# Edge stage of a graph layer: the sums of six pairs kept in PSUM for two node blocks, integer source indices

## What was changed

The source indices are stored in memory as integers, and the GpSimd conversion goes. The six pairs of a half step sum into one PSUM area of 512 columns, the first block's 256 and the next block's 256; a matmul of zeros clears it at the first pair. Each pair's place is the difference of two block numbers that TensorE loads into registers. VectorE adds both blocks to the node table once in a half step. The item table gives every block at least five pairs, so that six pairs never touch three blocks, and the node table gets one more block at its end.

```diff
-        agg = agg_room.enter_context(nc.sbuf_tensor("agg", [P, NT * D], F32))[:, :]
+        agg_all = agg_room.enter_context(nc.sbuf_tensor("agg", [P, (NT + 1) * D], F32))[:, :]
+        agg = agg_all[:, 0:NT * D]
...
-                c(dve.tensor_scalar(of_block[:, 0:1], pairs_i[:, :], 2.0, None, ALU.mult))
+                c(dve.tensor_scalar(of_block[:, 0:1], pairs_i[:, :], float(PAIRS - 1), 2.0, ALU.max, ALU.mult))
...
-                    for m in range(3):
+                    dve.tensor_copy(meta_out[:, :, 0, :].bitcast(I32),
+                                    meta_ps[:, 0, 0:CH].rearrange("p (h u) -> p h u", u=U))
+                    for m in range(1, 3):
...
-                        if not isinstance(half, int):
-                            sp.wait_ge(src_ready, half - 1)
-                        sp.dma_start(src_in[:, h, :], meta_cols[ds(half, 1), :, 0:U].rearrange("a p m -> (a p) m")) \
+                        done(sp, kv_made, (h, half - 2, PAIRS - 1))
+                        sp.dma_start(src_i[:, h, :],
+                                     meta_cols[ds(half, 1), :, 0:U].rearrange("a p m -> (a p) m").bitcast(I32)) \
                             .then_inc(src_landed[h], 16)
...
-                    done(sp, added, (h, half - 2, PAIRS - 1))
+                    if not isinstance(half, int):
+                        sp.wait_ge(added, half - 1)
...
                     pool.wait_ge(src_landed[h], landed(h, half))
-                    pool.sem_inc(gate_pool, 1)
-                    pool.tensor_copy(src_i[:, h, :], src_in[:, h, :]).then_inc(src_ready, 1)
-                    pool.wait_ge(src_ready, half + 1)
                     pool.sem_inc(gate_pool, 1)
...
+                        if p == 0:
+                            slot_free(pe, added, half)
+                            pe.matmul(agg_ps[:, :], zeros_r[:, :], w_hi[:, :], start=True, stop=False)
+                        first, b = (pe.value_load(blocks_in[0:1, h, u:u + 1], min_val=0, max_val=NT - 1)
+                                 for u in (0, 2 * p))
                         done(pe, onehot_made, at)
                         done(pe, kv_made, at)
-                        done(pe, added, before(h, half, p, 1))
                         for k in range(2):
-                            mm = pe.matmul(agg_ps[:, 0:D], onehot[:, p % 3, k, :], kv_in[:, 2 * p + k, D:2 * D],
-                                           start=(k == 0), stop=(k == 1))
+                            mm = pe.matmul(agg_ps[:, ds(nc.s_assert_within(b - first, 0, 1) * D, D)], onehot[:, p % 3, k, :],
+                                           kv_in[:, 2 * p + k, D:2 * D], start=False,
+                                           stop=(p == PAIRS - 1 and k == 1))
...
-                    if exists(half):
-                        if p == 0:
-                            dve.wait_ge(blocks_landed[h], landed(h, half))
-                            dve.sem_inc(gate_dve, 1)
-                        b = dve.value_load(blocks_in[0:1, h, 2 * p:2 * p + 1], min_val=0, max_val=NT - 1)
+                    if exists(half) and p == PAIRS - 1:
+                        dve.wait_ge(blocks_landed[h], landed(h, half))
+                        dve.sem_inc(gate_dve, 1)
+                        b0 = dve.value_load(blocks_in[0:1, h, 0:1], min_val=0, max_val=NT - 1)
                         done(dve, sum_made, at)
-                        done(dve, added, before(h, half, p, 1))
-                        dve.tensor_tensor(agg[:, ds(b * D, D)], agg[:, ds(b * D, D)], agg_ps[:, 0:D],
-                                          ALU.add).then_inc(added[p % 3], 1)
+                        slot_free(dve, added, half)
+                        two = agg_all[:, ds(b0 * D, 2 * D)]
+                        dve.tensor_tensor(two, two, agg_ps[:, :], ALU.add).then_inc(added, 1)
```

More of the change, by code:

```diff
@@ L531, in _ @@
                           allow_small_or_imprecise_dtypes=True).then_inc(s_iota, 1)
-                c(pool.memset(agg, 0.0))
+                c(pool.memset(agg_all, 0.0))
                 pool.wait_ge(s_count, 1)
@@ L700, in build_program @@
             ones_r = sb("ones_r", [P, P], F32R)
+            zeros_r = sb("zeros_r", [P, P], F32R)
             ea_in = sb("ea_in", [P, PAIRS, P])
@@ L703, in build_program @@
             ea_lo = sb("ea_lo", [P, PAIRS, P], F32R)
-            src_in = sb("src_in", [P, 2, U])
             meta_in = sb("meta_in", [P, 2, 2, U])
@@ L734, in build_program @@
             src_landed = [sem(f"src_landed{h}") for h in range(2)]
-            src_ready = sem("src_ready")
             gate_pool = sem("gate_pool3")
@@ L758, in build_program @@
             sum_made = each("sum_made")
-            added = each("added")
+            added = sem("added")
             block = s3.enter_context(nc.Block())
@@ L986, in _ @@
             def _(dve):
+                dve.memset(zeros_r[:, :].bitcast(F32), 0.0)
                 dve.memset(b_in, 0.0).then_inc(s_blank, 1)
```

## The program it belongs to

```python
q = x_norm @ Wq.T + bq;  k = x_norm @ Wk.T + bk;  v = x_norm @ Wv.T + bv     # 256 wide
dk = silu(edge_attr @ Wdk.T + bdk);  dv = silu(edge_attr @ Wdv.T + bdv)      # edge_attr: 64 wide
attn = sum(q[dst] * k[src] * dk, axis=1)
attn = silu(attn) * cosine_cutoff(edge_weight)
msg = v[src] * dv * attn[:, None]
agg = segment_sum(msg, dst, num_segments=6250)
out = x + agg @ Wo.T + bo
```

## Where the time went without the edit

| | |
|---|---|
| median of 3 runs | 2851.72 us (2850.86 to 2857.41) |
| profiled execution, its time | 2852.73 us |
| profiled execution, its span | 2850.8 us |
| TensorE busy | 2157.4 us (76%) |
| VectorE busy | 1924.3 us (68%) |
| ScalarE busy | 1394.5 us (49%) |
| GpSimd busy | 1424.1 us (50%) |
| edge stage | 432 pairs in 72 half steps |

### One profiled run, no edit

How to read it: one execution, slowest core, us unless ns; L and a number is a source line. 1 busy time by engine, 2 the same in 40 slices (tenths; PEclk the granted TensorE clock), 3 DMA queues, 4 the chain that set the end, 5 groups by cost and what they waited for, 6 DMA issues and landing times. The chain is left out here.

```text
span 2850.8 us, 62585 instructions
## 1 busy us (share of the span) xinstructions
PE 2157.4 (76%) x13532; PEld 1677.9 (59%) x13533; DVE 1924.3 (68%) x5181; ACT 1394.5 (49%) x2624; POOL 1424.1 (50%) x1573
## 2 busy tenths in 40 slices
PE   3930029999999999999999998810499999999900
PEld 2830016666666666666666666710499999999900
DVE  5542239999999999999999996440144444444433
ACT  1610026666666666666666662422254444544510
POOL 1431137777777777777777764047201222021066
PEclk9975569999999999999999999655699999999955
DMA  3420037777777777777777762532212222111144
GB/s 136 169 84 18 19 95 222 220 218 221 219 221 218 220 218 218 220 220 218 220 216 219 221 183 96 247 115 101 88 46 71 66 70 70 44 66 44 44 129 145
DMA packets 292015, 418.74 MB, mean 147 GB/s; under 512 B 77339, under 2 KB 216233, under 8 KB 291862
## 3 DMA queue, kind: packets, MB, share of 16 engines
q0 software_dynamic: 82560, 266.31, 31.1%
q1 hardware_dynamic: 202374, 145.74, 17.2%
q10 hardware_dynamic: 7056, 6.43, 0.6%
HBM read 346.58 MB, written 71.73 MB: 147 GB/s over the span
## 5 line engine op out<-in xcount | busy, mean ns | idle before, releaser
L861 POOL DMA_INDIRECT kv_in<-kv_table,src_i x864 | 832.4, 963 | 287.5 <-issue 177.8
L1003 DVE TENSOR_TENSOR kv_in<-kv_in,dkv 128x1024 f32<-128x1024 f32 x432 | 523.0, 1211 | 12.4 <-ACT dkv L903 12.3
L967 PE MATMUL agg_ps<-kv_in,onehot 128*128 128x256 f32 x1728 | 476.9, 398 | 47.8 <-DVE agg L1044 35.6
L903 ACT ACTIVATE dkv<-dkv 128x1024 f32<-128x1024 f32 x432 | 435.1, 1007 | 68.1 <-PE dkv L941 56.2
L967 PEld LDWEIGHTS agg_ps<-kv_in,onehot 128*128 128x128 f32 x1728 | 292.9, 189 | 138.8 <-issue 105.2
L1665 DVE TENSOR_TENSOR h_lo<-h,h_hi 128x512 fp32r<-128x512 f32 x212 | 195.9, 929 | 214.0 <-ACT h_hi L1636 214.0
L1031 DVE CUSTOM_DVE_ANT_0 kv_in<-kv_in,q_ps 128x256 f32<-128x256 f32 x864 | 324.0, 410 | 2.7 <-PE q_ps L957 2.7
L1632 ACT ACTIVATE h<-h_ps,b_cols 128x256 f32<-128x256 f32 x424 | 176.1, 466 | 300.9 <-PE h_ps L1584 300.9
L1021 DVE TENSOR_SCALAR onehot<-iota_free,meta_in,factor 128x128 f32<-128x128 f32 x864 | 280.6, 366 | 0.2
L956 PE MATMUL q_ps<-q_hi,onehot_t 128*128 x864 | 270.1, 334 | 12.2 <-issue 11.2
L1597 PE MATMUL y_ps<-w_hi,h_hi 128*128 128x256 f32 x848 | 245.0, 289 | 30.0 <-DVE h_lo L1665 30.0
(11 more groups left out here) (235 smaller groups left out, 4671.1 us busy)
## 6 DMA issues: line engine op xcount, KB each, us to landing
rel_in<-rel_rows SPq DMA_DIRECT2D x216, 128.0 KB
ea_in<-in_edge_attr_t SPq DMA_DIRECT2D x864, 32.0 KB
slot_x<-zero SPq DMA_DIRECT2D x16, 896.0 KB, 12.8
xs<-slot_x SPq DMA_DIRECT2D x55, 256.0 KB, 2.7
kv_in<-kv_table,src_i POOLq DMA_INDIRECT x864
slot_y<-y SPq DMA_DIRECT2D x53, 256.0 KB
kv_table<-kv_out SPq DMA_DIRECT2D x49, 256.0 KB
w_raw<-in_w POOLq DMA_DIRECT2D x12, 1024.0 KB
```

What stands on the lines that cost most here:

```text
L861: pool.indirect_dma_start(kv_in[:, u, :], None, kv_table, bass.IndirectOffsetOnAxis(ap=src_i[:, h, u:u + 1], axis=0)) \
L903: act.activation(dkv[:, p % 3, :, :], dkv[:, p % 3, :, :], ACT.Silu).then_inc(dkv_silu[p % 3], 1)
L967: mm = pe.matmul(agg_ps[:, 0:D], onehot[:, p % 3, k, :], kv_in[:, 2 * p + k, D:2 * D], start=(k == 0), stop=(k == 1))
L1003: dve.tensor_tensor(kv, kv, dkv[:, p % 3, :, :], ALU.mult).then_inc(kv_made[p % 3], 1)
```

## Forecast, written ahead of the run

TensorE was taken to bound the edge stage at 17.6 us a half step against 18.0; 0.4 us in 72 half steps, about 30 us, gave 2822 us, range 2775 to 2880.

## Measured

New time over old: 1.0786, so slower.

The changed kernel takes 3077.28 us (median of 4 runs, 3073.48 to 3082.29) against 2852.32 us before: a ratio of 1.0786, 95% interval [1.0765, 1.0808], 225 us slower. The whole difference lies in the edge stage: its sums run from 418 to 1712 us of the span before and from 417 to 1941 us after, 229 us longer. There are 1728 sums matmuls, four to a pair, and so 432 pairs in 72 half steps as before; the rule of five pairs a block added none.

The account below looks back on a forecast made before the run.

Parts of the forecast that it names:

- The step that failed: TensorE, before each pair's sums: the queue hides most of two register loads behind the q matmuls; no time given them.
- The way to a slower kernel that the prediction named: TensorE's register loads unhidden, 0.38 us a pair: 3.31 us a pair, 2985 us; half gives about 2905; slower 0.26.
- the waits for the addition: TensorE, edge stage: five of six waits for an addition go, of 10.4 us in 400.
- The conversion: GpSimd, edge stage: conversion and the wait behind it go, giving 0.9 us a half step and leaving 16.9 us.
- the additions: VectorE: six of 0.415 us become one of at most 0.83; 1.7 us a half step go, leaving about 16.2.
- TensorE's 17.6 us: Edge stage, longest path per half step: 17.3 us of busy time plus an estimated 0.3 for the zeroing matmul.
- The other case that the prediction gave: Edge stage: if TensorE's records overlap, GpSimd's 16.9 us a half step binds, some 75 us faster, 2775 us.

## Afterwards

### Why the prediction was wrong

The forecast was 2822 us, 1% faster, and the kernel took 3077.28 us, 7.9% slower.

**The main cause.** TensorE's instruction queue became the limit of the edge stage. Each pair's sums need two numbers from memory in registers, a subtraction and range checks to find their place in PSUM; the queue spends 1.2 us of records a pair on it. An ordinary pair went from 3.0 to 3.33 us, and the first pair of each half step of six to 4.42: 0.33 x 432 and 1.1 x 72 are some 220 of the 225 us that were lost. With this register work taken out, and all the rest of the change kept, the kernel took 2787.28 us, a ratio of 0.979 [0.9773, 0.9806] to the kernel before; with the register work alone put into the kernel before, it took 3010.73 us, 1.0575 [1.0558, 1.0593]. What is left of the change without it is faster than the kernel before, so no other part can be the main cause.

**The step that failed.** The prediction said "I expect the queue to hide most of them behind the q matmuls". "Them" are the two register loads before each pair's sums, and the prediction's sum of times gave them none. It was argued from the place of the loads, not from the queue's time. The q matmuls (they pick the q rows, and stand just ahead of the sums) last about 0.7 us; the register work takes 1.8 us from the first load to the first sum (1002.3 to 1004.13 us in one ordinary pair). The queue does run ahead of the array: there it starts the first load 0.7 us before the q matmuls, which stand ahead of the load in the program, begin (1002.98). That hides part of it: an ordinary pair became 0.33 us longer than before, and 0.45 us longer than the 2.88 us that a pair took, on average, with the register work taken out. The Trainium skill says under "Perfetto Trace Analysis", Sequencer Loop, that a sequencer pushes engine instructions into a queue and starts control instructions in its own microcode; the trace agrees, with a load that starts 0.7 us before matmuls that precede it in the program.

**The way to a slower kernel that the prediction named was nearly right.** It was that the register loads are not hidden. As their price it took 0.38 us a pair, the idle time before the q matmuls, where one register load already stood in the kernel before, and it gave 3.31 us a pair and 2985 us in all. An ordinary pair did take 3.33 us. That it came so near is in part luck: the 3.31 were 2.93 + 0.38, and the runs show 2.88 + 0.45. It lacked a second term: at the first pair of a half step the queue stands at the wait for the addition, the loads come behind it in order, and nothing runs ahead. That pair took 4.42 us, 1.1 us more than the others. With the loads moved ahead of that wait the kernel took 3003.93 us, 1.0551 in place of 1.0786, about 67 us less. The prediction counted the waits for the addition only as something that goes (five of six). What stands in order behind the sixth cost 1.1 us a half step, more than all six waits had (10.4 us in 400, or 0.47 us a half step).

**The conversion was worth more, the additions less than said.** The prediction gave the removed conversion on GpSimd 0.9 us a half step, 0.9 x 72 = 65 us, but let TensorE's 17.6 us bind, and so forecast only 30 us. With the integer indices alone the kernel took 2797.01 us, a ratio of 0.983 [0.9813, 0.9846], 50 us faster: GpSimd's gathers and its conversion, 16.9 + 0.9 = 17.8 us of the 18.0 of a half step, set the pace of the kernel before. Without the conversion the half step became 6 x 400 / 139 = 17.3 us, near the 16.9 that the gathers and subtractions need. The whole change without the register work gave 60 us; the 1.7 us of VectorE time saved in every half step, and the rest of the change, are thus worth some 10 us in all, 0.4%, about as much as the runs of one kernel differ (2789.70 to 2801.07 us). VectorE did not set the time.

**The 17.6 us for TensorE was too long.** The prediction let it bind, and it came from busy time (384 of 400 us for 133 pairs, 17.3 us a half step) plus 0.3 us for the matmul that clears the PSUM area. Without the register work a half step took 17.3 us with that matmul and a wait of 0.5 us included: TensorE did 139 pairs in 400 us with 383 us busy, so a pair's busy time fell from 2.89 to 2.76 us and was no floor. The other case that the prediction gave, GpSimd's 16.9 us binding and 2775 us in all, is near the 2787.28 us of that kernel. The Trainium skill says under "Perfetto Trace Analysis", in its opening note, that for judging how close a kernel is to roofline matmul busy time is a bad metric, because matmuls are pipelined; this case agrees as far as 2.89 us of a pair's busy time became 2.76 for the same matmuls.

**What stays open.** Whether the loads (2 x 0.30 us) or the checks and arithmetic behind them (0.6 us) cost more was not tried apart. Nor was a kernel tried that loads the first block's number once in a half step; the changed kernel loads it again before each of the six pairs.

### What to carry to other kernels

An address worked out at run time is paid for on the issuing engine's instruction queue, and the list of groups doesn't show it as busy: read the queue's own instructions by line, add them up for one turn of the loop, and compare that with the slack of the queue's semaphore waits. Put register loads ahead of a wait, not behind it, and ask for each wait that stays what stands in order behind it. An engine that is 99% busy need not be the one that sets the pace; here an engine at 78% did, through a serial conversion and a wait of 1 us that no busy share shows.

### What the runs showed of the hardware

- A register load on TensorE's queue takes 0.30 us each time (297 to 315 ns over 224 loads), with 0.15 us of register operations and an 18 ns check behind it; two in a row start about 0.7 us apart (1002.3 and 1003.0, 1010.0 and 1010.7).
- TensorE's queue runs ahead of the array: the sums' loads start while the products still run, at 1002.3 us, 0.7 us before the q matmuls that precede them in the program (1002.98), and of 1.2 us of records an ordinary pair showed 0.33 to 0.45. Where the loads stood behind a semaphore wait, the queue didn't run ahead, and the pair took 1.1 us more.
- GpSimd's indirect gathers follow each other at 1.26 us (0.95 us and 0.30 us before the next), in the kernel before as in the runs without the conversion, and with the subtractions between them make 16.9 of the 17.3 us of a half step once the conversion was gone.
- VectorE's busy time holds more than its work: the factor multiplication of 2 elements took a mean of 0.184 us with the integer indices alone, and 39.4 / 133 = 0.296 us in the kernel before. VectorE was busy 396 of 400 us there for 133 pairs and 395 for 139 pairs of the same instructions, so 99% busy was no limit. Why the records were longer was not settled.
